# One layer of attention and feed-forward in fp32r parts: keys and values of all heads projected first and kept in HBM

## The chip, the cores and the metric
The kernel runs on one core of a Trainium2 chip. The metric is the device time of one execution in microseconds. The core has TensorE (matrix products into PSUM), VectorE (DVE), ScalarE (ACT), GpSimd (POOL) and SyncE (SP), which issues all transfers between HBM and on-chip memory here. Each engine works off its own list of instructions in order; semaphores order them against each other.

## The reference
```python
x = x + attn(layernorm(x), wq, wk, wv, wo)
x = x + ffn(layernorm(x), W_base, b_base, W_gate, W_thr, b_thr, A_w, B_w)
# attn: x is 2 x 512 tokens x 512; 32 query heads, 8 key/value heads of 128
q, k, v = rope(x @ wq), rope(x @ wk), x @ wv
scores = q @ k.T * 128**-0.5     # one key head serves 4 query heads
allowed = (j <= i) & (j > i - 128)
attn = softmax(where(allowed, scores, lowest)) @ v @ wo
# ffn: x @ W_base.T + b_base + 2 * sum_e w_e * (x @ A_e.T) @ B_e.T, w from a gate over 8 experts
```
The window is 128 tokens wide, so a block of 128 queries sees its own block of keys and the one before it.

## The kernel before
Every fp32 operand of a large product is kept as two parts, hi (ACT copies it to fp32r) and lo (DVE or POOL subtracts hi from the original); a product is three matmuls, hi*hi, hi*lo and lo*hi (`three`). A weight arrives in one of 4 raw buffers (`RAW`), ACT splits it (`weight_split`), POOL subtracts (`weight_low`), and SP loads into a raw buffer once its lower part was taken.

First the 8 blocks of x are normalised, transposed and split (`xT_hi`, `xT_lo`). Then come 64 slots (`SLOTS`), one for each query head of each batch, in units (`UNITS`, 16) of 4 heads that share one key/value head and one batch; unit u is group u // 2, batch u % 2. TensorE's order in slot s: the projection of head s+1 (`project_heads`); the transposes of probability block s-4 (`transpose_probs`; block i of a unit takes all 4 heads, and block 0 has no upper half); the scores of head s (`scores`); the output projection of block s-5; the product with the values of block s-4 (`probs_v`); then the side items (`side_projections`): with j = s % 4, the keys of the next unit at j = 1, and at j = 0 and 2 half of the values of two neighbouring groups for one batch, in even groups only. An item uses one of the two banks `pj_bank` that the heads use too. So of 8 slots those of an even group have three items in four, those of an odd group one.

ACT's order in a slot: split of the output (`o_split`), the side items' swap or split, normalising of the last head (`normalise`), swap of the next head's halves, weight splits, split of the probabilities (`pT_split`), exponentials, split of the next head, split of keys. DVE: inverse of the sums, lower part of the head (`q_low`), lower part of the output, side items, `q_cos`, `pT_low`, masks with row minimum, `q_add`, sum into the residual. POOL: normalising of two blocks, scaling and addition of keys (`k_rope`), weight parts, lower part of keys (`k_low`).

Keys and values of the current units stay on chip (`k_hi`, `k_lo`, `v_hi`, `v_lo`, 24 KB a partition), the probabilities of two units in `probs`, 32 KB. Three or four slots from the end the four weights of the feed-forward (`wb`) are loaded and split. The feed-forward follows: `down_and_gate`, `gates`, `base`, `lora`, `finish`.


## Time and profile before
| | |
|---|---|
| median of 3 runs | 744.71 us (744.12 to 747.02) |
| the profiled execution | 744.07 us |
| its span in the trace | 742.3 us |
| mean granted TensorE clock | 0.984 of 2.4 GHz |
| busy: TensorE, DVE, ACT, POOL | 96%, 66%, 64%, 39% |
| moved by transfers | 27.75 MB |

The span is the time between the first and last instruction of the trace; 1.8 us of the execution lie around it. Times in the rows are microseconds from the start of the span unless ns is written. Durations of matmuls overlap each other; the distance between their starts tells what one costs.

### The profile page before, as it was taken

Reading aid. Unit: us, or ns where it says so; the run is one execution under the profiler, and the core shown is the slowest. Engines: PE = TensorE matmul, PEld = TensorE weight load, DVE = VectorE, ACT = ScalarE, POOL = GpSimd, SP = SyncE. Lnnn points to the kernel's source line nnn. Section 1 sums busy time; section 2 is a strip of 40 time slices with the busy share of each in tenths; the row PEclk is TensorE's granted clock in tenths of the full one; section 3 lists DMA queues with packets and bytes.
Section 4 is the critical chain, followed back from the end, with each engine's and each line's share of the span. In section 5 each row is a group of like instructions: output and inputs, shape, how many; then the busy total and the mean of one; then the engine's idle time right before and its main releaser. Section 6 shows DMA issues by size and latency. Waiting matters only on the chain.

```text
span 742.3 us, 11449 instructions
## 1 busy us (share of the span) xinstructions
PE 712.6 (96%) x3872; PEld 608.0 (82%) x3872; DVE 488.2 (66%) x1222; ACT 478.3 (64%) x1185; POOL 288.6 (39%) x260
## 2 busy tenths in 40 slices
PE   7797999999999999999999999999999999989887
PEld 5686888888888888888888888888888888868665
DVE  6765666767576576777566676766765767688742
ACT  2686677767666677767666677776676677774200
POOL 6653425343332435343333435342424334344300
PEclk8998999999999999999999999999999999999989
DMA  7212011111011002110101111101011101000011
...
DMA packets 15609, 28.47 MB, mean 38 GB/s; under 512 B 1856, under 2 KB 2112, under 8 KB 15552
## 3 DMA queue, kind: packets, MB, share of 16 engines
q1 hardware_dynamic: 15552, 27.75, 12.6%
...
## 4 chain that ended last, share of the span: by engine, by line
PE 86%; ACT 5%; DVE 4%; POOL 3%; issue 1%; DMA 1%; SPq 0%; ACTq 0%; DVEq 0%
PE pj L349 11%; PE pj L347 11%; PE pj L348 11%; PE ob L347 8%; PE ob L348 7%; PE ob L349 7%; PE pv L347 4%; PE pv L349 4%; PE pv L348 4%; PE tl L430 3%; PE sc L347 3%; PE sc L348 2%; PE sc L349 2%; PE tu L436 2%; POOL wo_lo L747 2%; PE sc L416 2%
## 5 line engine op out<-in xcount | busy, mean ns | idle before, releaser
L644 ACT ACTIVATE probs<-probs,row_min 128x256 f32<-128x256 f32 (+1 forms) x256 | 120.4, 472 | 89.1 <-DVE row_min L879 88.9
L775 POOL TENSOR_TENSOR probs<-probs,inv_sum 128x512 f32<-128x512 f32 x64 | 87.3, 1363 | 164.5 <-DVE inv_sum L886 164.5
L861 DVE TENSOR_TENSOR rope_cos<-pj,cos_sb 128x512 f32<-128x512 f32 x64 | 44.3, 692 | 132.7 <-PE sc L349 101.5
L584 ACT ACTIVATE rope_sin<-pj 64x512 f32<-64x512 f32 x128 | 75.9, 593 | 48.6 <-PE pj L349 47.6
L347 PE MATMUL ob<-wo_hi,oT_hi 128*128 128x512 f32 x256 | 102.5, 400 | 2.0 <-POOL wo_lo L747 2.0
L348 PE MATMUL ob<-wo_lo,oT_hi 128*128 128x512 f32 x256 | 101.1, 395 | 0.0
L347 PE MATMUL pj<-xT_hi,wq_hi 128*128 128x512 f32 x256 | 100.1, 391 | 0.5 <-POOL wq_lo L747 0.5
L349 PE MATMUL ob<-wo_hi,oT_lo 128*128 128x512 f32 x256 | 100.3, 392 | 0.0
L349 PE MATMUL pj<-xT_hi,wq_lo 128*128 128x512 f32 x256 | 100.0, 390 | 0.0
L348 PE MATMUL pj<-xT_lo,wq_hi 128*128 128x512 f32 x256 | 99.8, 390 | 0.0
L879 DVE CUSTOM_DVE_ANT_0 probs<-sc,band_sb 128x256 f32<-128x256 f32 (+1 forms) x256 | 84.1, 385 | 0.0
L747 POOL TENSOR_TENSOR wo_lo<-raw,wo_hi 128x512 fp32r<-128x512 f32 x34 | 43.6, 1295 | 51.7 <-ACT wo_hi L584 51.7
L747 POOL TENSOR_TENSOR wq_lo<-raw,wq_hi 128x512 fp32r<-128x512 f32 x32 | 41.8, 1307 | 55.9 <-ACT wq_hi L584 55.9
L347 PEld LDWEIGHTS ob<-wo_hi,oT_hi 128*128 128x128 f32 x256 | 48.6, 190 | 14.6 <-POOL wo_lo L747 6.4
L347 PE MATMUL sc<-k_hi,q_hi 128*128 128x256 f32 x192 | 59.5, 310 | 0.0
L890 DVE TENSOR_TENSOR low_lo<-tl,low_hi 128x512 fp32r<-128x512 f32 x64 | 44.2, 690 | 22.5 <-ACT low_hi L584 22.5
L349 PEld LDWEIGHTS ob<-wo_hi,oT_lo 128*128 128x128 f32 x256 | 48.5, 190 | 10.8
L347 PEld LDWEIGHTS pj<-xT_hi,wq_hi 128*128 128x128 f32 x256 | 48.3, 189 | 10.3 <-POOL wq_lo L747 0.7
L349 PEld LDWEIGHTS pj<-xT_hi,wq_lo 128*128 128x128 f32 x256 | 48.0, 188 | 10.2
L348 PEld LDWEIGHTS pj<-xT_lo,wq_hi 128*128 128x128 f32 x256 | 48.3, 189 | 9.3
L348 PEld LDWEIGHTS ob<-wo_lo,oT_hi 128*128 128x128 f32 x256 | 48.6, 190 | 7.2
L349 PE MATMUL sc<-k_hi,q_lo 128*128 128x256 f32 x192 | 54.4, 283 | 0.0
...
## 6 DMA issues: line engine op xcount, KB each, us to landing
raw<-in_wq SPq DMA_DIRECT2D x32, 256.0 KB, 2.6
raw<-in_wo SPq DMA_DIRECT2D x32, 256.0 KB, 2.7
resid<-in_x SPq DMA_DIRECT2D x8, 256.0 KB, 6.0
raw<-in_wk SPq DMA_DIRECT2D x8, 256.0 KB, 2.6
raw<-in_wv SPq DMA_DIRECT2D x8, 256.0 KB, 2.6
layer_out<-probs SPq DMA_DIRECT2D x8, 256.0 KB, 2.0
raw<-in_w_base SPq DMA_DIRECT2D x4, 256.0 KB, 3.5
...
```

Of the source, the lines that this page charges most:

```text
L347: nc.tensor.matmul(dst, lhs[0], rhs[0], start=start, stop=False)
L348: nc.tensor.matmul(dst, lhs[0], rhs[1], start=False, stop=False)
L349: return nc.tensor.matmul(dst, lhs[1], rhs[0], start=False, stop=stop)
L416: nc.tensor.matmul(sc_bank[0][:, 0:P], rope_cos[:, 0:P], k_first[:, t, :], start=True, stop=True)
L430: mm = nc.tensor.transpose(tl_bank[:, tok(h)], probs[:, w % 2, i, h, own], eye_sb[:, :])
L584: return nc.scalar.activation(dst, src, ACT.Copy)
L644: last = nc.scalar.activation(e, e, ACT.Exp, bias=row_min[:, s % SMALL, i:i + 1], scale=-1.0, accum_out=row_sum[:, s % SMALL, i:i + 1])
L747: nc.gpsimd.tensor_tensor(lo, raw[:, at % RAW, :], f32(hi), ALU.subtract).then_inc(w_lo_ready, 1)
L775: nc.gpsimd.tensor_tensor(e, e, inv, ALU.mult).then_inc(probs_b_ready, 1)
L861: TT(rope_cos[:, :], pj_bank[TURN["q", s] % 2][:, :], cos_sb[:, :], ALU.mult).then_inc(proj_taken, 1)
L879: last = nc.vector.tensor_tensor_reduce(out=probs[:, u % 2, i, j, 0:w], in0=sc_bank[p][:, c0:c0 + w], in1=band_sb[:, 2 * P - w:2 * P], sca ...
L890: TT(low_lo[:, :], tl_bank[:, :], f32(low_hi[:, :]), ALU.subtract).then_inc(low_taken, 1)
```

## The change
The 16 key items and 16 values items are put into one order of 32 (`ITEMS`). Items 0 to 23 run ahead of the heads, in ticks, and the last 8 two by two in slots 0 to 3; head 0 is projected ahead of item 20. A values item now is one block of tokens for four groups (12 matmuls of 512 columns). Items use four banks of their own (those of `tl`, `tu`, `pv`, `ob`). DVE and ACT put the hi and lo parts into stage buffers (which lie in `pT`, `oT` and `stage`), SP stores them in HBM. Unit u's keys (0.59 MB with the first block in plain fp32) and values (0.52 MB) are loaded into one of two buffers a unit ahead. The addition of the rotated keys and their lower part move from POOL to DVE; the key's cosine product takes its scale in the same instruction (`scalar_tensor_tensor`). The probabilities have one buffer of 16 KB, of which odd units use the transposed order of tiles. All 8 value weights have buffers of their own; key weights use two buffers of the ring of `wo`. The order of loads at the start puts two value weights ahead of x block 3. The weights of the feed-forward are split in slots 48 to 53. Transposed y goes to `raw`, normalised y to three places.

```diff
+def items_in_order():
+
+    keys = [("k", u) for u in range(UNITS)]
+    values = [("v", n) for n in range(2 * BLOCKS)]
+    order = values[:QB]
+    for n in range(QB):
+        k, v = keys[QB * n:], values[QB + 3 * n:]
+        order += [k[0], k[1], v[0], k[2], v[1], k[3], v[2]] if n < QB - 1 else [k[0], k[1], v[0], k[2], k[3], v[1], v[2]]
+    return order
+
+
+ITEMS = items_in_order()
+ITEM = {what: n for n, what in enumerate(ITEMS)}
+
+TICKS = 24
+FIRST_HEAD = 20
+IN_SLOTS = [[24, 25], [26, 27], [28, 29], [30, 31]]
+
+
+def items_at(tick):
+    if tick < TICKS:
+        return [tick]
+    return IN_SLOTS[tick - TICKS] if tick - TICKS < len(IN_SLOTS) else []
...
+    order = [("wv", 0, -1), ("wv", 1, -1), ("wv", 2, -1), ("wv", 3, -1), ("wk", 0, 1), ("wk", 1, 3), ("wv", 4, 4),
+             ("wv", 5, 6), ("wk", 2, 7), ("wv", 6, 8), ("wv", 7, 9), ("wk", 3, 10), ("wq", 0, 13), ("wk", 4, 14),
+             ("wq", 1, 16), ("wk", 5, 17), ("wq", 2, 20), ("wk", 6, 21), ("wk", 7, TICKS), ("wq", 3, TICKS + 1)]
...
+            add = add + [("wb", (0, 2, 3, 5).index(f))]
...
+        def tile(u, i, j):
+
+            return probs[:, i, j, :] if u % 2 == 0 else probs[:, j, i, :]
...
+            def store_item(n):
+                kind, number = ITEMS[n]
+                if kind == "v":
+                    sp.wait_ge(item_taken, n + 1)
+                    sp.dma_start(values_dram[number].rearrange("p a h n -> p a (h n)"), f32(v_stage[number % VS]))\
+                        .then_inc(v_out[number % VS], 16)
+                else:
+                    sp.wait_ge(k_lo_ready, number + 1)
+                    sp.dma_start(keys_dram[number], f32(k_stage[number % 2])).then_inc(k_out[number % 2], 16)
+                    sp.wait_ge(k_first_ready, number + 1)
+                    sp.dma_start(first_dram[number], first_stage[:, number % 2, :]).then_inc(k_out[number % 2], 16)
+
+            def load_keys(u):
+                sp.wait_ge(k_out[u % 2], 32 * (u // 2 + 1))
+                if u >= 2:
+                    sp.wait_ge(scores_done, 8 * (u - 1))
+                sp.dma_start(f32(k_sb[:, u % 2, :, :]), keys_dram[u]).then_inc(k_in[u % 2], 16)
+                sp.dma_start(k_first[:, u % 2, :], first_dram[u]).then_inc(k_in[u % 2], 16)
+
+            def load_values(u):
+                g, t = group_of(u), batch_of(u)
+                n = g // QB * BLOCKS + t * QB
+                for number in range(n + 1, n + QB):
+                    sp.wait_ge(v_out[number % VS], 16 * (number // VS + 1))
+                if u >= 2:
+                    sp.wait_ge(pv_done, QB * (u - 1))
+                for part in range(2):
+                    sp.dma_start(f32(v_sb[:, u % 2, part, :, :]),
+                                 values_dram[n:n + QB, :, part, g % QB, :].rearrange("i p n -> p i n"))\
+                        .then_inc(v_in[u % 2], 16)
...
             load_x(0)
             load_x(1)
             sp.dma_start(eye_sb[:, :], eye[:, :]).then_inc(eye_in, 16)
             load_x(2)
-            load_x(3)
             load_weight(0)
             load_weight(1)
+            load_x(3)
+            load_weight(2)
+            load_weight(3)
+            for b in range(QB, BLOCKS):
+                load_x(b)
             sp.dma_start(cos_sb[:, :], cos_t[:, :]).then_inc(rope_tables_in, 16)
             sp.dma_start(sin_sb[:, :], sin_t[:, :]).then_inc(rope_tables_in, 16)
-            for b in range(QB, BLOCKS):
-                load_x(b)
-            load_weight(2)
-            load_weight(3)
             sp.dma_start(band_sb[:, :], band[:, :]).then_inc(tables_in, 16)
             sp.dma_start(ag_sb[:, :], a_gate[:, :]).then_inc(tables_in, 16)
             sp.dma_start(bt_sb[:, :], b_thr[:, :]).then_inc(tables_in, 16)
-            for at in range(RAW, len(WEIGHTS)):
-                if WEIGHTS[at][0] == "wb" and WEIGHTS[at][1] == 0:
-                    sp.wait_ge(k_lo_ready, UNITS)
-                    sp.dma_start(bl_sb[:, :], b_lora[:, :]).then_inc(lora_bias_in, 16)
-                    sp.dma_start(bb_sb[:, :], b_base[:, :]).then_inc(lora_bias_in, 16)
-                load_weight(at)
+            for at in weights_at(-1):
+                load_weight(at + RAW)
+            for tick in range(TICKS + SLOTS):
+                if tick >= 2:
+                    for n in items_at(tick - 2):
+                        store_item(n)
+                for at in weights_at(tick):
+                    if at + RAW < len(WEIGHTS):
+                        load_weight(at + RAW)
+                if tick in (8, 9):
+                    load_keys(tick - 8)
+                if tick in (18, 19):
+                    load_values(tick - 18)
+                s = tick - TICKS
+                if s >= PER_GROUP and s % PER_GROUP == 0:
+                    if s // PER_GROUP + 1 < UNITS:
+                        load_keys(s // PER_GROUP + 1)
+                if s >= 2 * PER_GROUP and s % PER_GROUP == 0:
+                    load_values(s // PER_GROUP)
...
+            def first_values():
+
+                for b in range(QB):
+                    if b == 0:
+                        transpose_x(0)
+                        transpose_x(1)
+                        pe.wait_ge(w_hi_ready, NTH["wv", 3] + 1)
+                    for part, x_part in enumerate((xT_hi, xT_lo)):
+                        pe.wait_ge(xT_lo_ready if part else xT_hi_ready, b + 1)
+                        for c in range(KT):
+                            nc.tensor.matmul(item_bank[b][:, :], x_part[:, c, tok(b)], wv_hi[:, 0:QB, tok(c)],
+                                             start=(part == 0 and c == 0), stop=False)
+                    if b < 2:
+                        transpose_x(b + 2)
+                pe.wait_ge(w_lo_ready, NTH["wv", 3] + 1)
+                for b in range(QB):
                     for c in range(KT):
-                        mm = nc.tensor.matmul(pj_bank[0][:, :], w[:, tok(c)], x_part[:, c, cols(0)],
-                                              start=(n == 0 and c == 0), stop=(n == 2 and c == KT - 1))
-                mm.then_inc(proj_done, 1)
-
-            def project_heads(kind, number):
-
-                n = TURN[kind, number]
-                if kind == "q":
-                    u, j = unit_of(number), number % PER_GROUP
-                    w_hi, w_lo = wq_hi[:, j, :], wq_lo[:, j, :]
-                    pe.wait_ge(w_lo_ready, NTH["wq", group_of(u) * PER_GROUP + j] + 1)
+                        mm = nc.tensor.matmul(item_bank[b][:, :], xT_hi[:, c, tok(b)], wv_lo[:, 0:QB, tok(c)],
+                                              start=False, stop=(c == KT - 1))
+                    mm.then_inc(item_done, 1)
+                    transpose_x(QB + b)
...
+            def project_item(n):
+
+                kind, number = ITEMS[n]
+                wait(pe, item_taken, n - 3)
+                if kind == "k":
+                    g, t = group_of(number), batch_of(number)
+                    pe.wait_ge(w_lo_ready, NTH["wk", g] + 1)
+                    pe.wait_ge(xT_lo_ready, (t + 1) * QB)
+                    w = weight_parts("wk", g)
+                    for c in range(KT):
+                        mm = three(item_bank[n % 4][:, :], (w[0][:, tok(c)], w[1][:, tok(c)]),
+                                   (xT_hi[:, c, cols(t)], xT_lo[:, c, cols(t)]), c == 0, c == KT - 1)
                 else:
-                    u = number
-                    w_hi, w_lo = wk_hi[:, :], wk_lo[:, :]
-                    pe.wait_ge(w_lo_ready, NTH["wk", group_of(u)] + 1)
+                    half, b = divmod(number, BLOCKS)
+                    groups = slice(half * QB, (half + 1) * QB)
+                    pe.wait_ge(xT_lo_ready, b + 1)
+                    pe.wait_ge(w_lo_ready, NTH["wv", half * QB + 3] + 1)
+                    for c in range(KT):
+                        mm = three(item_bank[n % 4][:, :], (xT_hi[:, c, tok(b)], xT_lo[:, c, tok(b)]),
+                                   (wv_hi[:, groups, tok(c)], wv_lo[:, groups, tok(c)]), c == 0, c == KT - 1)
+                mm.then_inc(item_done, 1)
...
+            first_values()
+            for n in range(QB, TICKS):
+                if n == FIRST_HEAD:
+                    project_head(0)
+                project_item(n)
...
+                for n in items_at(TICKS + s):
+                    project_item(n)
...
+            for n in range(QB):
+                x_split(QB + n)
+                for at in weights_at(n):
+                    weight_split(at)
+                if n:
+                    take_item(n - 1)
+            take_item(QB - 1)
+            for n in range(QB, TICKS):
+                for at in weights_at(n):
+                    weight_split(at)
+                take_item(n)
+                split_item(n - 2)
+                if n == FIRST_HEAD:
+                    swap(0)
+                if n == FIRST_HEAD + 2:
+                    q_split(0)
+            split_item(TICKS - 2)
+            split_item(TICKS - 1)
...
+            def k_scale(u):
                 pool.wait_ge(k_swapped, u + 1)
-                nc.gpsimd.tensor_tensor(k_sin[:, :], k_sin[:, :], sin_sb[:, :], ALU.mult).then_inc(k_scaled, 1)
-                pool.wait_ge(k_scaled, u + 1)
-                pool.wait_ge(proj_taken, TURN["k", u] + 1)
-                nc.gpsimd.tensor_tensor(k_rot[:, :], k_rot[:, :], k_sin[:, :], ALU.add).then_inc(k_added, 1)
-
-            def k_low(u):
-                t = batch_of(u)
-                pool.wait_ge(k_hi_ready, u + 1)
-                nc.gpsimd.tensor_tensor(k_lo[:, cols(t)], k_rot[:, :], f32(k_hi[:, cols(t)]), ALU.subtract)
-                nc.gpsimd.tensor_copy(k_first[:, t, :], k_rot[:, 0:P]).then_inc(k_lo_ready, 1)
+                nc.gpsimd.tensor_tensor(k_sin[:, u % 2, :], k_sin[:, u % 2, :], sin_sb[:, :], ALU.mult)\
+                    .then_inc(k_scaled, 1)
...
+            for n in range(TICKS):
+                for at in weights_at(n):
+                    weight_low(at)
+                scale_item(n)
+                if n >= QB + 1:
+                    first_of_item(n - 1)
...
+                nc.vector.scalar_tensor_tensor(k_rot[:, u % 2, :], item_bank[n % 4][:, :], -SM_SCALE, cos_sb[:, :], ALU.mult,
+                                               ALU.mult).then_inc(item_taken, 1)
+
+            def v_low(n):
+                dve.wait_ge(v_hi_ready, n + 1)
+                TT(v_stage[n % VS][:, 1, :], item_bank[ITEM["v", n] % 4][:, :], f32(v_stage[n % VS][:, 0, :]), ALU.subtract)\
+                    .then_inc(item_taken, 1)
...
+            def add_item(n):
+                kind, u = ITEMS[n]
+                if kind == "k":
+                    dve.wait_ge(item_taken, n + 1)
+                    dve.wait_ge(k_scaled, u + 1)
+                    TT(k_rot[:, u % 2, :], k_rot[:, u % 2, :], k_sin[:, u % 2, :], ALU.add).then_inc(k_added, 1)
+
+            def low_item(n):
+                kind, u = ITEMS[n]
+                if kind == "k":
+                    dve.wait_ge(k_hi_ready, u + 1)
+                    TT(k_stage[u % 2][:, 1, :], k_rot[:, u % 2, :], f32(k_stage[u % 2][:, 0, :]), ALU.subtract)\
+                        .then_inc(k_lo_ready, 1)
...
+            for n in range(QB, TICKS):
+                low_item(n - 3)
+                take_item(n)
+                add_item(n - 1)
+                if n == FIRST_HEAD:
+                    q_cos(0)
+                if n == FIRST_HEAD + 1:
+                    q_add(0)
+            add_item(TICKS - 1)
...
+                for n in range(TICKS - 3, TICKS) if s == 0 else items_at(TICKS + s - 2) if s > 1 else []:
+                    low_item(n)
+                if s:
+                    for n in items_at(TICKS + s - 1):
+                        take_item(n)
...
+                if s:
+                    for n in items_at(TICKS + s - 1):
+                        add_item(n)
```

## Rows read from the trace of the kernel before
**Rows 1.** The page's busy times: engine, us, share of the span, instructions.
```profile
PE 712.6 (96%) x3872; PEld 608.0 (82%) x3872; DVE 488.2 (66%) x1222; ACT 478.3 (64%) x1185; POOL 288.6 (39%) x260
```
**Rows 2.** Stretches: from:to, length, busy times (instructions), TensorE's granted clock, DMA share, GB/s.
```profile
0.00:13.20 13.20, 7.72 (x40) 6.46 (x40) 8.01 (x15) 4.82 (x7) 7.06 (x17) 0.96 0.84 286
13.20:24.20 11.00, 10.34 (x40) 8.12 (x40) 8.74 (x16) 3.90 (x7) 8.54 (x12) 0.74 0.23 81
24.20:52.70 28.50, 25.02 (x153) 22.14 (x153) 19.88 (x49) 22.09 (x55) 15.74 (x15) 1.00 0.20 57
52.70:68.50 15.80, 10.88 (x57) 9.49 (x56) 11.21 (x28) 11.56 (x31) 9.72 (x8) 0.78 0.31 83
...
298.00:628.00 330.00, 328.90 (x1817) 283.32 (x1817) 218.29 (x565) 230.91 (x582) 126.53 (x102) 1.00 0.12 33
```
**Rows 3.** TensorE's timeline, start: start, length, what, [idle before, who ended it].
```profile
13.24 2.08 PE L368 MATMUL pj<-xT_hi,wk_hi 128*128 128x512 f32 x4 [0.69 <-ACT xT_hi L584]
...
30.70 0.49 PE L416 MATMUL sc<-k_first,rope_cos 128*128 128x128 f32 x2 [3.47 <-DVE q_lo L871]
...
59.07 0.65 PE L430 MATMUL tl<-eye_sb,probs 128*128 128x128 f32 x4 [3.46 <-ACT probs L653]
...
63.28 0.76 PE L347 MATMUL pv<-low_hi,v_hi 128*128 128x512 f32 x1 [1.46 <-DVE low_lo L890]
```
**Rows 4.** TensorE's timeline, slot 32: first matmul of each piece.
```profile
340.18 0.39 PE L347 MATMUL pj<-xT_hi,wq_hi 128*128 128x512 f32 x1
...
342.90 0.60 PE L430 MATMUL tl<-eye_sb,probs 128*128 128x128 f32 x4
343.34 0.39 PE L416 MATMUL sc<-k_first,rope_cos 128*128 128x128 f32 x2
...
344.64 0.40 PE L347 MATMUL ob<-wo_hi,oT_hi 128*128 128x512 f32 x1
...
347.38 0.39 PE L347 MATMUL pv<-low_hi,v_hi 128*128 128x512 f32 x1
...
348.06 0.28 PE L347 MATMUL pj<-wv_hi,xT_hi 128*128 128x256 f32 x1
...
350.94 0.40 PE L347 MATMUL pj<-xT_hi,wq_hi 128*128 128x512 f32 x1
```
**Rows 5.** SP's timeline: issue of the ninth transfer.
```profile
4.47 0.43 SPq L324 DMA_DIRECT2D sin_sb<-in_sin_t  x1
```
**Rows 6.** Transfers by line: count, KB each, median us from issue to landing.
```profile
layer_out<-probs SPq DMA_DIRECT2D x8, 256.0 KB, 2.0
...
sin_sb<-in_sin_t SPq DMA_DIRECT2D x1, 256.0 KB, 6.2
```
**Rows 7.** Groups by form: busy us, mean ns | idle before, who ended it.
```profile
L584 ACT ACTIVATE rope_sin<-pj 64x512 f32<-64x512 f32 x128 | 75.9, 593 | 48.6 <-PE pj L349 47.6
...
L747 POOL TENSOR_TENSOR wq_lo<-raw,wq_hi 128x512 fp32r<-128x512 f32 x32 | 41.8, 1307 | 55.9 <-ACT wq_hi L584 55.9
...
L850 DVE TENSOR_TENSOR k_rot<-pj,cos_key 128x512 f32<-128x512 f32 x16 | 11.1, 692 | 28.6 <-ACT k_sin L626 28.4
```
**Rows 8.** TensorE's timeline: first matmul of slot 58 and of slot 61.
```profile
610.45 0.39 PE L347 MATMUL pj<-xT_hi,wq_hi 128*128 128x512 f32 x1
...
636.33 0.39 PE L347 MATMUL pj<-xT_hi,wq_hi 128*128 128x512 f32 x1
```
**Rows 9.** ACT's timeline, slot 32: normalising of head 31.
```profile
341.46 0.79 ACT L653 ACTIVATE probs<-probs,inv_sum 128x128 f32<-128x128 f32 x2
```
**Rows 10.** ACT's timeline, slot 62: two of the feed-forward's weights.
```profile
651.27 1.15 ACT L584 ACTIVATE wo_hi<-raw 128x512 fp32r<-128x512 f32 x2
```
**Rows 11.** TensorE's timeline, slot 63: scores of head 63.
```profile
659.11 0.49 PE L416 MATMUL sc<-k_first,rope_cos 128*128 128x128 f32 x2 [2.28 <-DVE q_lo L871]
```
**Rows 12.** The stretch around slot 63, columns as in rows 2.
```profile
655.00:672.00 17.00, 13.78 (x70) 11.31 (x69) 14.50 (x34) 10.49 (x31) 5.44 (x7) 0.90 0.00 1
```
**Rows 13.** DVE's timeline: lower part of head 0, beside two weight parts on POOL.
```profile
28.90 1.75 DVE L871 TENSOR_TENSOR q_lo<-rope_cos,q_hi 128x512 fp32r<-128x512 f32 x1 [1.19 <-POOL band_sb L789]
```

429 lines of the change are left out of this document (196 added, 233 removed).

## The prediction
> **What bounds the kernel now.** I read the page's busy times first: TensorE is busy for 96% of the span [rows 1]. That alone doesn't say that TensorE sets the end, so I read the same thing by stage. Between 298 and 628 us it works for 328.9 of 330 us; before 68.5 us it does not: 0 to 13.2 us holds little but warm-up, and 24.2 to 52.7 and 52.7 to 68.5 have 3.5 and 4.9 us of idle in them [rows 2]. TensorE's own timeline names the waits: scores of head 0 stand 3.47 us, the first transposes of probabilities 3.46 us, the first product with the values 1.46 us [rows 3]. So in the loop only fewer TensorE instructions, or shorter ones, help; in the first 70 us more work to put between waits helps.
>
> **What a slot is made of.** The start of one piece to the start of the next, not the mean duration (matmuls overlap), is the price. In slot 32: projection of a head 340.18 to 342.90 = 2.72 us (12 matmuls, 0.227 each), four transposes 0.44, scores 1.30, output projection 2.74, three matmuls with the values 0.68, a values item of 24 narrow matmuls 348.06 to 350.94 = 2.88 [rows 4]. A key item is 12 wide ones, 2.72.
>
> **Terms of the sum.**
> (1) *Items.* The same multiply-adds are done. Keys: 12 wide matmuls before and after. Values: 24 of 256 columns (2.88) become 12 of 512 columns (2.72), so 16 items give 16 x 0.16 = 2.6 us. That gain is contained in the accounts below.
> (2) *Start.* Today the first keys begin at 13.24, behind all four x blocks [rows 3]. The new first product wants x block 0 and the upper parts of four value weights. The last of these is the ninth transfer, as the sine table is today, with the same bytes ahead: issued at 4.47, landed 6.2 later = 10.7 [rows 5, 6]; one ACT split of about 0.6, so TensorE starts at 11.3. The granted clock is 0.96 over 0 to 13.2 and 0.74 over 13.2 to 24.2 [rows 2]: 1.1 and 5.7 us at the 1.2 GHz level, one stretch from 12.1 to 18.9, after TensorE had done little but transposes since 6. The new start is idle just before too, so I keep that stretch. Four items (48 x 0.227 = 10.9) and six sets of transposes (2.6) are 13.5 us at full speed; 0.8 + 6.8/2 = 4.2 are done by 18.9, the rest ends at 28.2.
> (3) *Projections ahead of the heads.* 20 items and head 0's projection: 21 x 2.72 = 57.1, to 85.3. This holds if no other engine is slower than 2.72 us per item. In a cycle of 7 items (4 of keys, 3 of values, 19.1 us of TensorE) and some 5.5 weights, with 0.59 for each half of ACT's swap and for a split of its own, 0.69 for a DVE pass and 1.3 for a POOL pass [rows 7]: ACT 4 x 3 x 0.59 + 3 x 0.59 + 5.5 x 0.59 = 12.1; DVE 4 x 3 x 0.69 + 3 x 0.69 = 10.3; POOL 4 x 1.3 + 4 copies of a quarter (0.3) + 5.5 x 1.3 = 13.6. All fit, and with four banks TensorE may run three items ahead. The new k_cos is a three-operand form that isn't in the trace: between 0.69 (nearest) and twice that; 4 x 0.69 more still fits.
> (4) *Slots 0 to 3* now hold two items each: 2.72 + 1.30 + 5.44 = 9.46, four of them 37.8; slot 4: 2.72 + 0.44 + 1.30 + 0.68 = 5.1. Without a wait slot 5 would start at 128.3.
> (5) *New waits.* In slot 0 the lower part of head 0 (q_low) now stands on DVE behind the addition of the last key: after the item's end come swap 1.2, POOL's scaling 1.3, addition 0.7, q_low 0.7, with signals 4.2; TensorE is there after 2.72: 1.5 us idle. In slot 4 TensorE reaches the first product with values after 4.5 us; ACT, free some 1.1 us into the slot, does normalise 0.8, two value splits 1.2, the swap 1.2, two weight splits 1.25 and the probabilities' split 0.6, then DVE 0.7 = 6.8: 2.3 us idle (1.46 today). The 3.46 us wait at 59.07 goes: between the scores of head 3 and the transposes lie two items and a head, 8.2 us, where 9.0 + 2.72 - 4.9 = 6.8 did in slots without items. What is late next there is ACT by about 0.8 us of slack. Slot 5 starts at 132.1.
> (6) *Compare.* Today slot 5 starts at 68.5 with 14 key and 13 value items still in the loop: 14 x 2.72 + 13 x 2.88 = 75.5, together 144.0. Gain 11.9 us.
> (7) *Loop without filler.* After an item is removed a slot should be 9.0 (7.9 where the unit's first block is transposed). Slots 58 to 60 have none and take 25.88 us from 610.45 to 636.33, that is 9.0 + 9.0 + 7.9, without idle [rows 8]. What covers the waits is thin: in slot 32, after a slot without an item, ACT ends normalising at 342.25, TensorE transposes at 342.90 [rows 4, 9]: 0.65 us, paid if it goes wrong in 15 units = 1 to 10 us. I take 0, as three such slots in a row show no drift. The two-weight slots keep their small wait.
> (8) *Probabilities in one buffer* cost nothing: tiles of the next unit are written by heads whose scores TensorE issues behind the transposes that read them.
> (9) *Round trip.* Per unit 0.59 MB of keys and 0.52 of values go out and in. SP's waits are for work of earlier items; behind SP's stores stand weight loads, which have four buffers and are issued a tick or two later than possible, harmless at 2.72 us per tick. A store lands in 2.0 us for 256 KB [rows 6]; twice the size and a load behind it stay within a unit of 35 us. Until item 21 is stored 11 of each kind (12.2 MB), 16 weights (4.2) and the first two units' loads (2.2) move in 62 us, 300 GB/s; the start moved 286 GB/s at a share of 0.84 [rows 2], so 340 at full share. It fits with 12% to spare.
> (10) *End.* The four base weights leave slots 61 and 62, where ACT's two splits each stand on the chain (1.15 us at 651.27), and the scores of head 63 wait 2.28 us [rows 10, 11]. Without them about 0.3 remains: 2.0. The granted clock of 0.90 over 655 to 672 is 3.4 us at the 1.2 GHz level, behind that wait: 1.7 more [rows 12]. Together 3.7. The rest of the end is as it was.
>
> **Sum.** 11.9 + 3.7 = 15.6 us; the profiled execution's 744.07 (span 742.3; 1.8 around it; the median of three is 744.71) gives 728.5. The unpriced small things of (3), (5) and (7) pull upwards: I say 729.
>
> **A rule that speaks against it.** The addition and the lower part of keys move from POOL to DVE and read two SBUF operands each. The trace shows such a pass at 1.75 us instead of 0.69 with POOL at work beside it [rows 13]. The Trainium skill, "SBUF — State Buffer", "Who interferes with whom", says that a VectorE instruction with two SBUF inputs and a GpSimd instruction that reads SBUF block each other for their whole length. By that rule the figures below for the first rival hold; without it, 0.
>
> **Rivals.** (A) DVE or POOL paces the projections: if each of a cycle's 8 two-operand passes waits for a whole POOL pass of 1.3 us, DVE needs 10.3 + 10.4 = 20.7 against 19.1, +1.6 per 7 items, about +5 over 20, and up to 2 more in slots 0 to 4: 731 to 737. For: the 1.75. Against: POOL reads only 70% of the time, and three items of lead absorb single waits. (B) Slot 4 doesn't heal: ACT's lag makes the transposes wait too and the clock falls to the 1.2 GHz level as over 52.7 to 68.5 (granted 0.78, 7 us) [rows 2]: 2 + 3 = +5, 734. Against: 24.2 to 52.7 held 3.47 us idle at 1.00. (C) Better: the low stretch at the start goes (3.4) and both waits of (5) (3.8): 721. (D) Slower: the loop loses its cover. If ACT's chain (swap, splits, masks, exponentials, normalising) is really 9.5 and not below 9.0, the items had been hiding it: 59 slots x 0.5 = 29, 758. It decides from 0.26 us per slot; against it stand the three slots of [rows 8]. Its relative: transfers drain at 200 GB/s, not 340: 18.6 MB need 93 us for 62, +30, again 758. (E) The change doesn't do what it says: waits of the projections for landed stores eat the gain, 742 to 747.
>
> **Chances.** Forecast (725 to 731) 0.50, A 0.18, B 0.10, C 0.08, D 0.08, E 0.06. The range 721 to 738 leaves D, E and a little of A out, about 0.2. A measurement of this kernel can tell about 0.5% from no change: faster by over 0.5% 0.87, within 0.05, slower 0.08.
>
> **What would show it.** Right: TensorE's first wide matmul near 11.3; the first head's scores near 88 to 90; slots 5 to 60 at 9.0 and 7.9 with no idle but wo_lo's; slot 5 near 132; no 2.28 us wait near the end. Wrong: DVE passes of over 1 us on most keys and item starts over 2.9 apart (A), a clock below 1.0 near 125 us (B), full share of the transfers during the projections, idle before transposes in each unit's first slot (D).

## The result and the profile after

The changed kernel takes 732.16 us (median of 4 runs, 732.13 to 732.46), against 745.48 for the kernel before on the same chip: ratio 0.9831, 95% interval 0.9814 to 0.9848. The profiled execution took 732.13 us with a span of 730.3. The forecast was 729.0, range 721 to 738. By the two spans (742.3 and 730.3) 12.0 us were gained, where the sum had 15.6. The transfers moved 63.41 MB, for 27.75.

The page's busy times, to be read against [rows 1]: TensorE has 192 instructions less and is busy for 97% of the span; DVE has taken over passes of POOL.
```profile
PE 707.3 (97%) x3680; PEld 596.9 (82%) x3680; DVE 513.0 (70%) x1254; ACT 477.2 (65%) x1185; POOL 257.1 (35%) x227
```
Stretches, columns as in [rows 2], cut where the stages of the new kernel begin, from the first wide matmul: first items, items ahead of the heads, slots 0 to 3, slot 4, slot 5, slots 6 to 60.
```profile
11.50:28.20 16.70, 16.65 (x73) 13.57 (x74) 9.92 (x20) 4.37 (x8) 10.44 (x14) 0.82 0.38 129
28.20:85.30 57.10, 57.10 (x252) 47.28 (x253) 40.45 (x47) 34.41 (x59) 35.88 (x34) 1.00 0.82 285
85.30:124.90 39.60, 38.16 (x189) 32.12 (x188) 28.80 (x71) 29.17 (x72) 18.86 (x19) 1.00 0.47 162
124.90:132.90 8.00, 5.45 (x32) 4.59 (x31) 5.83 (x14) 6.47 (x15) 3.73 (x4) 1.00 0.49 166
132.90:144.20 11.30, 10.87 (x50) 8.83 (x49) 6.45 (x17) 6.06 (x17) 1.67 (x2) 0.85 0.58 203
144.20:627.30 483.10, 481.38 (x2599) 411.54 (x2598) 349.67 (x927) 356.95 (x931) 157.42 (x112) 1.00 0.20 63
```
From 28.2 to 85.3 TensorE is never idle, with the transfers busy for 0.82 of the time. What is left of the waits is in the two rows of slots 4 and 5, and in slot 5 the granted clock is 0.85: over 11.3 us that is 3.4 us at the 1.2 GHz level.

TensorE's timeline: the first wide matmul, the first item behind the first four, slot 0, its scores, slot 4's product with the values, slot 5, its product, slot 61, and the two waits at the end of the heads.
```profile
11.55 2.07 PE L430 MATMUL tl<-wv_hi,xT_hi 128*128 128x512 f32 x4 [3.58 <-ACT wv_hi L650]
...
28.09 0.47 PE L409 MATMUL tl<-xT_hi,wo_hi 128*128 128x512 f32 x1
...
85.33 0.39 PE L409 MATMUL pj<-xT_hi,wq_hi 128*128 128x512 f32 x1
...
89.64 0.49 PE L484 MATMUL sc<-k_first,rope_cos 128*128 128x128 f32 x2 [1.44 <-DVE q_lo L988]
...
132.10 0.47 PE L409 MATMUL pv<-pT,v_sb 128*128 128x512 f32 x1 [2.55 <-DVE pT L1007]
...
132.87 0.40 PE L409 MATMUL pj<-xT_hi,wq_hi 128*128 128x512 f32 x1
...
143.40 0.50 PE L409 MATMUL pv<-pT,v_sb 128*128 128x512 f32 x1 [0.43 <-DVE pT L1010]
...
627.27 0.39 PE L409 MATMUL pj<-xT_hi,wq_hi 128*128 128x512 f32 x1
...
648.10 0.49 PE L484 MATMUL sc<-k_first,rope_cos 128*128 128x128 f32 x2 [0.73 <-DVE q_lo L988]
...
655.63 0.55 PE L500 MATMUL tl<-eye_sb,probs 128*128 128x128 f32 x3 [1.42 <-ACT probs L728]
```
Slot 61 began at 636.33 before [rows 8], so 9.06 of the 12.0 us lie ahead of it; from slot 61 to the end of the span it was 105.97 us and is 103.03, which are the other 2.94. Against [rows 11] the wait for q_lo at the end is 0.73 and not 2.28, and the stretch of [rows 12] now has a granted clock of 1.00:
```profile
655.00:672.00 17.00, 16.37 (x94) 14.20 (x95) 14.96 (x22) 7.35 (x15) 7.08 (x9) 1.00 0.01 1
```
Slot 5 takes 11.33 us and not 9.0. ACT's timeline says what its product with the values waited for:
```profile
142.02 0.60 ACT L650 ACTIVATE pT<-tu 128x512 fp32r<-128x512 f32 x1 [2.80 <-DMA values<-pT]
```
The upper half of pT was the stage of the last values item until its store had landed. SP's timeline says why that was so late:
```profile
131.08 1.55 SPq L329 DMA_DIRECT2D raw<-in_wq  x2
133.56 0.33 SPq L329 DMA_DIRECT2D raw<-in_wo  x1
133.99 0.37 SPq L347 DMA_DIRECT2D k_sb<-keys  x1
...
134.88 1.96 SPq L335 DMA_DIRECT2D values<-stage  x1
136.89 0.43 SPq L335 DMA_DIRECT2D values<-pT  x1
```
The item's data were ready at 128.5, by DVE's timeline (first fence). Its store stands in SP's program behind the weight loads of slot 4, which wait until POOL has freed their raw buffers at 132.3 and 133.5 (second), and behind the keys of unit 2: 8.4 us late, in a queue that issued nothing from 128.8 to 131.1. From its issue to ACT's start at 142.02 it took another 5.1 us; the median of the eleven stores of this kind is 4.1.
```profile
127.83 0.68 DVE L951 TENSOR_TENSOR pT<-ob,pT 128x512 fp32r<-128x512 f32 x1
```
```profile
129.79 2.49 POOL L837 TENSOR_TENSOR wo_lo<-raw,wo_hi 128x512 fp32r<-128x512 f32 x2 [4.27 <-ACT wo_hi L650]
132.24 1.29 POOL L837 TENSOR_TENSOR wq_lo<-raw,wq_hi 128x512 fp32r<-128x512 f32 x1
```

The groups by form of the passes that the prediction's rule speaks of (line 966, the addition, and line 972, the lower part) and of the new three-operand form:
```profile
L966 DVE TENSOR_TENSOR k_rot<-k_rot,k_sin 128x512 f32<-128x512 f32 x16 | 17.4, 1090 | 2.4 <-POOL k_sin L849 2.3
L972 DVE TENSOR_TENSOR oT<-k_rot,oT 128x512 fp32r<-128x512 f32 x16 | 14.1, 889 | 1.2 <-ACT oT L650 1.2
L946 DVE SCALAR_TENSOR_TENSOR k_rot<-tu,cos_sb 128x512 f32<-128x512 f32 x5 | 3.5, 692 | 3.4 <-ACT k_sin L689 3.4
```

### The profile page after: what moved, and what is told of

It reads as the page before. It is cut to its first block, busy times and chain, and to the rows that moved or that the text cites. A ratio compares the mean times of both kernels' runs of the same rounds, so it can differ in the third digit from the quotient of the medians.

```text
span 730.3 us, 11252 instructions
## 1 busy us (share of the span) xinstructions
PE 707.3 (97%) x3680; PEld 596.9 (82%) x3680; DVE 513.0 (70%) x1254; ACT 477.2 (65%) x1185; POOL 257.1 (35%) x227
## 3 DMA queue, kind: packets, MB, share of 16 engines
q1 hardware_dynamic: 43968, 63.41, 26.3%
## 4 chain that ended last, share of the span: by engine, by line
PE 87%; POOL 3%; ACT 3%; DVE 3%; DMA 1%; issue 1%; SPq 1%; ACTq 0%; DVEq 0%
PE ob L409 8%; PE pj L411 8%; PE pj L409 8%; PE pj L410 8%; PE ob L410 8%; PE ob L411 8%; PE pv L409 4%; PE pv L411 4%; PE pv L410 4%; PE tl L500 3%; POOL wo_lo L837 3%; PE sc L409 3%; PE sc L410 3%; PE sc L411 3%; PE tu L506 2%; PE sc L484 2%
## 5 line engine op out<-in xcount | busy, mean ns | idle before, releaser
L869 POOL TENSOR_TENSOR probs<-probs,inv_sum 128x512 f32<-128x512 f32 x64 | 93.9, 1467 | 235.1 <-DVE inv_sum L1003 235.1
L409 PE MATMUL ob<-wo_hi,oT 128*128 128x512 f32 x256 | 101.9, 398 | 2.0 <-POOL wo_lo L837 2.0
L410 PE MATMUL ob<-wo_lo,oT 128*128 128x512 f32 x256 | 100.4, 392 | 0.0
L411 PE MATMUL ob<-wo_hi,oT 128*128 128x512 f32 x256 | 99.7, 389 | 0.0
L837 POOL TENSOR_TENSOR wo_lo<-raw,wo_hi 128x512 fp32r<-128x512 f32 x40 | 51.9, 1307 | 56.5 <-ACT wo_hi L650 56.5
L409 PEld LDWEIGHTS ob<-wo_hi,oT 128*128 128x128 f32 x256 | 48.2, 188 | 14.5 <-POOL wo_lo L837 6.5
L409 PE MATMUL sc<-k_sb,q_hi 128*128 128x256 f32 x192 | 59.3, 309 | 0.0
L1007 DVE TENSOR_TENSOR pT<-tl,pT 128x512 fp32r<-128x512 f32 x64 | 44.0, 688 | 18.7 <-ACT pT L650 18.7
L410 PEld LDWEIGHTS pj<-xT_lo,wq_hi 128*128 128x128 f32 x256 | 48.5, 189 | 10.2
L411 PEld LDWEIGHTS pj<-xT_hi,wq_lo 128*128 128x128 f32 x256 | 48.4, 189 | 10.2
L411 PEld LDWEIGHTS ob<-wo_hi,oT 128*128 128x128 f32 x256 | 48.1, 188 | 10.6
L409 PEld LDWEIGHTS pj<-xT_hi,wq_hi 128*128 128x128 f32 x256 | 48.4, 189 | 10.1
L410 PEld LDWEIGHTS ob<-wo_lo,oT 128*128 128x128 f32 x256 | 48.4, 189 | 7.1
L411 PE MATMUL sc<-k_sb,q_lo 128*128 128x256 f32 x192 | 54.0, 281 | 0.0
```

Of the source, the lines that this page charges most:

```text
L409: nc.tensor.matmul(dst, lhs[0], rhs[0], start=start, stop=False)
L410: nc.tensor.matmul(dst, lhs[0], rhs[1], start=False, stop=False)
L411: return nc.tensor.matmul(dst, lhs[1], rhs[0], start=False, stop=stop)
L837: nc.gpsimd.tensor_tensor(lo, raw[:, at % RAW, :], f32(hi), ALU.subtract).then_inc(w_lo_ready, 1)
L869: nc.gpsimd.tensor_tensor(e, e, inv, ALU.mult).then_inc(probs_b_ready, 1)
L1007: TT(low_lo, tl_bank[:, :], f32(low_hi), ALU.subtract).then_inc(low_taken, 1)
```

## The experiments

Each number below is from one profiled execution, unless a median is given. The granted clock falls at the start of every run for either 3.4 or 6.8 us, with nearly the same program ahead of it: up to 1.7 us until slot 0. The first wide matmul comes at 10.7 to 11.6. So effects are read within slots, not from the span alone.

| kernel | span | slot 0 starts | slots 0 to 5 | slot 6 starts | slot 61 to the end |
|---|---|---|---|---|---|
| changed kernel | 730.3 | 85.33 | 58.87 | 144.20 | 103.03 |
| all items ahead | 736.1 | 106.28 | 43.72 | 150.00 | 103.13 |
| narrow values | 730.2 | 84.92 | 58.71 | 143.63 | 103.54 |
| base weights late | 733.5 | 83.52 | 59.53 | 143.05 | 107.39 |
| keys on POOL | 741.0 | 91.98 | 62.82 | 154.80 | 103.10 |
| more stores | 736.4 | 83.31 | 64.90 | 148.21 | 103.94 |
| head 0 first | 727.3 | 83.40 | 57.81 | 141.21 | 103.02 |
| store first | 728.6 | 84.24 | 58.15 | 142.39 | 103.14 |
| low first | 730.8 | 84.13 | 59.41 | 143.54 | 104.23 |
| both of these | 726.7 | 83.71 | 56.29 | 140.00 | 103.75 |
| wo first | 725.8 | 84.38 | 59.78 | 144.16 | 102.39 |
| combination | 724.1 | 84.00 | 55.50 | 139.50 | 105.37 |
| combination, end kept | 721.3 | 83.73 | 55.52 | 139.25 | 102.81 |

**All items ahead.** What does it bring that eight items stay in slots 0 to 3?
```diff
-TICKS = 24
+TICKS = 32
-IN_SLOTS = [[24, 25], [26, 27], [28, 29], [30, 31]]
+IN_SLOTS = []
```


> All 32 items run ahead of the heads, none in slots 0 to 3; the same instructions otherwise. Theory (the gain is work put between waits that TensorE otherwise stands through): slots 0 to 3 fall from 9.5 to about 5 us, not to the 4.0 us of work they hold, slot 4 waits for probabilities again, and the clock may fall to 1.2 GHz: slot 5 starts at 139 to 145 instead of 132.9, span 737 to 743. Rival (the gain came from projecting ahead as such, or from wider matmuls): span stays at 730 to 731.

Slot 6 starts 5.8 us later and the span is 5.8 longer. TensorE's timeline shows what the items had covered: the scores in slots 1 to 3 now wait for q_lo by 2.41 (shown), 0.95 and 1.83 us, and slot 4 for pT as before.
```profile
115.60 0.80 PE L484 MATMUL sc<-k_first,rope_cos 128*128 128x128 f32 x2 [2.41 <-DVE q_lo L988]
...
138.62 0.47 PE L409 MATMUL pv<-pT,v_sb 128*128 128x512 f32 x1 [2.37 <-DVE pT L1007]
```
```profile
114.00:144.00 30.00, 23.24 (x102) 19.14 (x103) 20.36 (x55) 22.99 (x63) 11.48 (x10) 0.83 0.19 54
```
Two things make up the loss. The listed waits of slots 0 to 5 are 7.56 us in place of 4.42. And the granted clock is 0.83 over the 30 us from 114 on (last fence), 10.2 us at the 1.2 GHz level, where the changed kernel has 3.4: that is 3.4 us more. TensorE's start, 0.7 earlier here, takes some of it back. The same instructions, put between the waits, are worth 5.8 us: that part of the gain comes of order alone, and more than half of it is the clock.

**Narrow values.** The value items as 24 matmuls of 256 columns, as before.
```diff
-                    for c in range(KT):
-                        mm = three(item_bank[n % 4][:, :], ...
+                    for a in range(2):
+                        pair = slice(half * QB + 2 * a, half * QB + 2 * a + 2)
+                        for c in range(KT):
+                            mm = three(item_bank[n % 4][:, a * 2 * D:(a + 1) * 2 * D], ...
```


> The 12 values items behind the first four are made with 24 matmuls of 256 columns, as before the change, instead of 12 of 512. Theory (a values item costs 2.88 narrow and 2.72 wide): 12 x 0.16 = 1.9 us more, span 732.2. Rival (the wider instruction is a large part of the gain, or none): 734 or more, or 730.3.

TensorE's timeline, first matmul of a values item, of the keys item behind it and of the next values item:
```profile
51.38 0.28 PE L409 MATMUL tu<-wv_hi,xT_hi 128*128 128x256 f32 x1
...
54.25 0.40 PE L409 MATMUL pv<-xT_hi,wo_hi 128*128 128x512 f32 x1
...
56.99 0.28 PE L409 MATMUL ob<-wv_hi,xT_hi 128*128 128x256 f32 x1
```
A narrow item takes 2.87 us and the wide one behind it 2.74; with wide items all are 2.72 apart. That is 0.17 for each pair, 2.0 for the 12 items, as term (1) had it. The span shows nothing of it (730.2): item 4 started 1.84 us earlier here (26.25), the clock at the start having been low for 3.4 us and not 6.8, and slot 5 had no wait of TensorE and took 10.61 us in place of 11.33, while the end took 0.5 more.

**Base weights late.** The feed-forward's base weights back in slots 61 and 62.
```diff
-        if g == KV_HEADS - 2 and f in (0, 2, 3, 5):
-            add = add + [("wb", (0, 2, 3, 5).index(f))]
+        if SLOTS - 3 <= s < SLOTS - 1:
+            add = add + [("wb", 2 * (s - SLOTS + 3)), ("wb", 2 * (s - SLOTS + 3) + 1)]
```


> The four weights of the feed-forward are split in slots 61 and 62 again. Theory (they made the scores of head 63 wait 2.28 us before the change and 0.73 after, and the clock fell behind that wait): wait near 2.3 again, a stretch at 1.2 GHz behind it, 1.6 + 1.7 = 3.3 us more from the start of slot 61 to the end, span 733 to 734. Rival (the end's gain came from elsewhere): same end.

The end takes 4.36 us more. TensorE's timeline and a stretch of the end:
```profile
648.89 0.49 PE L484 MATMUL sc<-k_first,rope_cos 128*128 128x128 f32 x2 [2.28 <-DVE q_lo L988]
...
657.53 0.66 PE L500 MATMUL tl<-eye_sb,probs 128*128 128x128 f32 x4 [0.94 <-ACT probs L728]
```
```profile
648.00:658.00 10.00, 8.18 (x38) 6.76 (x38) 8.51 (x22) 6.52 (x19) 3.59 (x6) 0.83 0.00 0
```
The waits of before are back, 2.28 and 0.94 for 0.73 and 1.42 (+1.07), and 0.17 of 10 us, 1.7, is lost to the clock behind the first: 2.8, the size of term (10)'s gain. The remaining 1.6 lie in the feed-forward, where the low stretch was 10.2 us long here and 6.8 in the changed kernel; that this follows from the edit was not shown, and in low first it was 10.2 us long too.

**Keys on POOL.** The addition and the lower part of the keys back on POOL, the rest as changed.
```diff
                 if kind == "k":
                     k_scale(number)
+                    pool.wait_ge(k_scaled, number + 1)
+                    pool.wait_ge(item_taken, n + 1)
+                    nc.gpsimd.tensor_tensor(k_rot[:, number % 2, :], k_rot[:, number % 2, :], k_sin[:, number % 2, :],
+                                            ALU.add).then_inc(k_added, 1)
...
-                low_item(n - 3)
                 take_item(n)
-                add_item(n - 1)
```


> Addition and lower part of the keys go back from DVE to POOL. Theory (POOL then needs 13.6 + 8 x 1.3 = 24 us for a cycle of 7 items against TensorE's 19.1, three items of lead absorb some): TensorE waits for item banks, head 0's slot starts 6 to 14 us later than 85.3, span 736 to 744. Rival (POOL is off the path as it was before the change): 730.

```profile
50.00:70.00 20.00, 15.30 (x68) 12.15 (x66) 2.79 (x5) 8.10 (x14) 16.17 (x16) 0.98 0.73 258
```
```profile
69.94 0.80 PE L409 MATMUL pv<-xT_hi,wo_hi 128*128 128x512 f32 x1 [4.70 <-DVE k_rot L961]
...
98.74 0.49 PE L484 MATMUL sc<-k_first,rope_cos 128*128 128x128 f32 x2 [3.88 <-DVE q_lo L1003]
```
In the stretch (first fence) POOL is busy for 16.2 of 20 us and DVE for 2.8; TensorE's timeline (second) shows the projections standing 4.70 us and head 0's scores 3.88. The span is 10.7 us longer, so 89% of the gain of 12.0 hangs on the move to DVE, the one step against which the rule spoke. The clock has a part in it: around these two waits it is 0.87 over 65 to 104, 10.1 us at the 1.2 GHz level; the changed kernel has none there, but 3.4 us in slot 5, where this one has none. DVE's passes did become longer, as the groups of the result show; but DVE had the time for them and POOL had not.

**More stores.** 256 KB more to HBM in each of ticks 4 to 23, 5.2 MB.
```diff
             for tick in range(TICKS + SLOTS):
+                if 4 <= tick < TICKS:
+                    sp.wait_ge(rope_tables_in, 16 * 2)
+                    sp.dma_start(scratch_dram[tick], cos_sb[:, :]).then_inc(scratch_out, 16)
```


> One more store of 256 KB to unused HBM in each of the ticks 4 to 23, 5.2 MB. Theory (the round trip uses 285 GB/s at a DMA share of 0.82, 348 full, so 12 to 18% is to spare): 18.6 + 5.2 MB need 68 us, over the 57 to 62 there are: share near 1.0, and the start of slot 0 moves by 3 to 8 us, span 733 to 738. Rival (much room left, or the stages' buffers hide it): below 1 us, 731.

```profile
50.00:92.00 42.00, 38.50 (x171) 31.98 (x169) 29.30 (x36) 23.12 (x40) 20.52 (x22) 0.97 1.04 381
```
```profile
86.69 0.63 ACT L656 ACTIVATE oT<-k_rot 128x512 fp32r<-128x512 f32 x1 [1.48 <-DMA first_keys<-first_stage]
...
89.41 0.63 ACT L656 ACTIVATE oT<-k_rot 128x512 fp32r<-128x512 f32 x1 [2.09 <-DMA first_keys<-first_stage]
```
Slot 0 starts no later (83.31): the lead of the buffers lasts to that point, with the transfers at a share of 1.04 from 50 to 92 us (first fence). Then ACT's key splits wait for stores (second fence, its timeline), head 0's q_lo stands behind them, its scores wait 3.50 us, and slot 0 takes 16.09 us. Of the 4.9 us more in slot 0 some 3.4 are the clock, 0.79 over these 16.09. So 6.1 us are lost, at another place than a later slot 0. The transfers of the changed kernel (285 GB/s at 0.82) fit, and 381 GB/s at full share is more than the 340 that step (9) worked out.

**Head 0 first.** DVE's q_low(0) ahead of the addition of the last key.
```diff
+            q_low(0)
             add_item(TICKS - 1)
...
-                if s < SLOTS:
+                if 0 < s < SLOTS:
                     q_low(s)
```


> DVE makes the lower part of head 0 before it adds the last early key, not after. Theory (the 1.44 us wait for the scores of head 0 at 89.64 is only this order): the wait is gone, slot 5 starts near 131.4 instead of 132.87, span 728.9 instead of 730.3. Rival (the engines behind are as late as before, the wait moves to slot 4): idle in slot 4 grows from 2.55 to about 4, span 730.3.

Slot 0 takes 10.33 us and not 11.18, its wait is 0.58 and not 1.44: 0.85 of the expected 1.4. 0.58 is left because q_lo itself took 1.37 us here with POOL's scaling beside it, and 0.69 in the changed kernel. The wait in slot 4 stays at 2.55, so the rival that it grows is out.

**Store first.** The two last values items stored ahead of SP's loads of slot 4.
```diff
-                if tick >= 2:
-                    for n in items_at(tick - 2):
+                if tick >= 2 and tick != TICKS + 5:
+                    for n in items_at(tick - 2) + ([30, 31] if tick == TICKS + 4 else []):
```


> SP stores the last two values items in slot 4 ahead of that slot's weight and key loads, not in slot 5 behind them. ACT's 2.8 us wait for the store in slot 5 should be gone in either theory. Theory A (the fall of the granted clock at 134 us comes from the 2.55 us idle in slot 4): the clock falls all the same, slot 5 shrinks from 11.3 only to about 10.7, span 729.7. Theory B (the late store costs all of slot 5's excess): slot 5 is 9.0 at full clock, span 728.0.

SP's timeline, ACT's, and the stretch of slot 5:
```profile
128.79 0.45 SPq L335 DMA_DIRECT2D values<-pT  x1
```
```profile
137.54 0.60 ACT L650 ACTIVATE pT<-tl 128x512 fp32r<-128x512 f32 x1
138.03 0.59 ACT L650 ACTIVATE pT<-tu 128x512 fp32r<-128x512 f32 x1
```
```profile
131.78:142.39 10.61, 10.61 (x50) 8.89 (x49) 8.08 (x21) 7.69 (x24) 1.69 (x2) 0.84 0.42 142
```
The store goes out 8.1 us earlier (7.0 when counted from the start of slot 5), ACT's split of the upper half stands right behind that of the lower, slot 5 has no idle; yet it takes 10.61 and not 9.0, all of it the clock: 0.16 of 10.61 is 1.7. So two causes were in slot 5's 2.33 us: the late store (0.72 here; in other runs with the late store the wait went from none, in narrow values, to 1.34, in wo first, and slot 5 from 10.61 to 12.25) and a low clock behind slot 4's wait.

**Low first, and both.** ACT's and DVE's split of head 0's probabilities ahead of the swap of head 5, in slot 4.
```diff
+                if s == 4:
+                    pT_split(0)
                 if s + 1 < SLOTS:
                     swap(s + 1)
...
+                if s == 4:
+                    pT_low(0)
                 if s + 1 < SLOTS:
                     q_cos(s + 1)
...
```


> In slot 4 ACT and DVE split the transposed probabilities before they turn to head 5, so the product with the values need not wait 2.55 us. Stores as in the changed kernel. Theory A: idle at 132.1 gone, clock at 1.00 there; but the late store still lands at 142.0, so TensorE, 2.5 us earlier, waits about 3 us for the upper part in slot 5: slot 6 starts at 144.0 as before, span 730 (within 1). Rival (the store was never on the path): span 726.

> Both edits of the two kernels before together. Theory: idle of slot 4 (2.55) and the excess of slot 5 (2.33: 0.43 idle, half-speed stretch and what follows) both go, slot 6 starts near 139.3, span 725.5, time 727.3; more than the sum of the two alone. Rival (each alone gives its part, they add): span 727.0 or more.

TensorE's timeline with low first alone:
```profile
134.92 0.62 PE L484 MATMUL sc<-k_first,rope_cos 128*128 128x128 f32 x2 [1.83 <-DVE q_lo L990]
...
142.74 0.50 PE L409 MATMUL pv<-pT,v_sb 128*128 128x512 f32 x1 [1.26 <-DVE pT L1012]
```
Slot 4 falls from 7.94 to 5.61 us, but slot 5 grows to 14.20: the swap of head 5 has moved back, so its scores wait 1.83, and TensorE arrives at the late store earlier. Alone the edit loses 0.54 us over slots 0 to 5, the store's edit gains 0.72, both gain 2.58: each had been the cover of the other's wait. With both the clock stays at 1.00 in slot 5 of the profiled execution. The expected 4.8 were not reached: of slot 4's 2.55 us, 1.83 came back as the wait for q_lo. The profiled execution is the fastest of four (728.50 to 731.49, median 730.02); the mean granted clock is 0.993 in it and 0.988 to 0.991 in the others, of which there is no trace. The ratio to the kernel before is 0.9811 [0.9778, 0.9843], which isn't told apart from the changed kernel's 0.9831 [0.9814, 0.9848]. So the 2.58 stands for one execution, and that the two edits help each other in all of them is not shown.

**wo first.** Of the two output weights of slots 8g + 5, the first is split ahead of the swap.
```diff
+                early = weights_at(TICKS + s)[:1] if s >= 8 and s % 8 == 5 else []
+                for at in early:
+                    weight_split(at)
                 if s + 1 < SLOTS:
                     swap(s + 1)
-                for at in weights_at(TICKS + s):
+                for at in weights_at(TICKS + s)[len(early):]:
```


> In each slot 8g+5 ACT splits the first of the two output weights before it swaps head s+1, while it would wait for TensorE, instead of behind the swap. Theory (those slots take 9.63 and not 9.0 us, seven times, because POOL's lower part comes 0.3 us late and TensorE restarts cold in its queue): all slots 9.0, span 4.4 us less than 730.3, near 726. Rival (ACT's chain is then the bound, as it has only 0.3 us of slack in such a slot): slots 8g+6 wait for q_lo instead, no gain.

The seven slots with two weights (six of them between 6 and 60, and slot 61) fall from 9.62 to 9.00, and their listed wait of 0.28 or 0.29 is gone. 7 x 0.63 = 4.4, and the span is 4.5 shorter (slots 0 to 5 take 0.9 more here, and slot 0 starts 0.95 earlier). The prediction had left these as they were.

**The combination.** Head 0 first, store first, low first, wo first; the first four wo weights split among the items; and q_low of head 63 ahead of DVE's moments of block 2.
```diff
-             ("wq", 1, 16), ("wk", 5, 17), ("wq", 2, 20), ("wk", 6, 21), ...
+             ("wo", 1, 15), ("wq", 1, 16), ("wk", 5, 17), ("wo", 2, 18), ("wq", 2, 20), ("wk", 6, 21), ("wo", 3, 22), ...
...
+                if s == SLOTS - 2:
+                    q_low(s + 1)
                 if s - 5 >= LAST_R:
```


> All edits together: head 0's lower part first, the last stores first in slot 4, probabilities' split first in slot 4, the first four output weights split during the ticks, wo first in the slots 8g+5, and at the end the lower part of head 63 ahead of the moments. Theory: 0.9 (slot 0) + 2.6 (slots 4 and 5) + 1.2 (the new 1.83 us wait for q_lo in slot 5 shrinks by the two weight splits) + 4.4 + 0.7 = 9.8 us off 730.3: span 720.5, time 722.3. Rival (waits come back elsewhere, the low clock stretches too): 725 or more.

The median is 726.15 us (5 executions), ratio to the kernel before 0.9755 [0.9742, 0.9768], 3.9 above what was expected. Slots 6 to 60 did as wo first had told (3.8 us less). Slots 0 to 5 gained 3.4 of the expected 4.7: slot 0 takes 11.19 us, so head 0 first brings nothing here. And the end takes 105.37 us, 3.0 more than with wo first. TensorE's timeline and a stretch there:
```profile
646.73 0.68 PE L501 MATMUL tl<-eye_sb,probs 128*128 128x128 f32 x4 [2.17 <-ACT probs L729]
```
```profile
640.00:655.00 15.00, 12.83 (x64) 10.50 (x63) 11.85 (x25) 8.09 (x22) 5.51 (x8) 0.89 0.00 1
```
The wait for q_lo (0.73) is gone and the one for the probabilities is 2.17 and not 1.42: the masks of head 63 stand behind other DVE work, so scores that come earlier don't make them earlier. The sum of the waits is the same; but the clock, 1.00 with the two short ones, is 0.89 over 15 us with the long one: 1.7 us. About as much again lies in the feed-forward, where the low stretch was 10.2 us long and with wo first 6.8.

**The combination, end kept.** The same without the edit for head 63.


> All edits of the combination except the one at the end: head 0's lower part first, the two late stores first, head 0's upper split first in slot 4, the four first wo weights split among the projections, the first of two wo weights split ahead of the swap; q_low of head 63 stands again where the changed kernel has it. The combination with it came to a span of 724.1 us: up to slot 61 it was 8.5 us ahead of the changed kernel, but from there to the end it took 105.4 us and not 102.4 as in the run with wo first. Theory: moving q_low(63) forward only joins the waits of 0.73 and 1.42 us to one of 2.17 us (the masks of head 63 stand behind the same DVE passes as before), and behind that wait the clock is granted half for 3.41 us, +1.7; the rest, 1.7, is the low stretch at the FFN, 10.24 us long instead of 6.83. So without the edit the two waits 0.7 and 1.4 are back, no low clock at the end of the heads, slot 61 to the end 102.4: span 721 (722.8 if the FFN's low stretch is 10.24 us again), median of times about 723.5 to 725. Rival: the shortfall is chance of the clock's phase and not of this edit: then the end takes 105 again and the span is 724. Slot 0 to slot 6 take 55.5 us as in the combination, with one wait of about 1.0 for q_lo in slot 5.

```profile
638.69 0.49 PE L485 MATMUL sc<-k_first,rope_cos 128*128 128x128 f32 x2 [0.74 <-DVE q_lo L994]
...
646.24 0.66 PE L501 MATMUL tl<-eye_sb,probs 128*128 128x128 f32 x4 [1.43 <-ACT probs L729]
```
```profile
640.00:655.00 15.00, 13.57 (x76) 11.43 (x74) 13.48 (x28) 8.09 (x21) 5.67 (x8) 1.00 0.00 1
```
Both waits are back (TensorE's timeline), the clock is 1.00 again (the stretch), the low stretch of the feed-forward is 6.8 us long, the end takes 102.81 and the span is 721.3, as expected. The median is 723.30 us (722.52 to 724.08, 5 executions), ratio 0.9716 [0.9695, 0.9737]: 8.9 us below the changed kernel by medians, and the best version found. It isn't chance of one execution: the mean granted clock is 0.991 to 0.993 in all five and 0.986 to 0.988 in all five of the combination, and the intervals of the two ratios do not meet.

In this kernel head 0 first has lost its effect: slot 0 takes 11.21 us. DVE's timelines show why; here, and with head 0 first alone:
```profile
82.49 1.59 DVE L990 TENSOR_TENSOR rope_cos<-rope_cos,rope_sin 128x512 f32<-128x512 f32 x1
```
```profile
82.16 0.69 DVE L984 TENSOR_TENSOR rope_cos<-rope_cos,rope_sin 128x512 f32<-128x512 f32 x1
...
85.44 1.37 DVE L988 TENSOR_TENSOR q_lo<-rope_cos,q_hi 128x512 fp32r<-128x512 f32 x1
```
The added wo weight of tick 22 has its lower part on POOL from 81.79 to 83.53, beside DVE's addition for head 0: 1.59 us for 0.69. The Trainium skill, "SBUF — State Buffer", "Who interferes with whom", says that a VectorE instruction with two SBUF inputs contends with a GpSimd instruction that reads SBUF; here the trace agrees, 0.9 us on the path of head 0.

## Why the prediction was right, and where it missed

| step | forecast | measured |
|---|---|---|
| (2) first wide matmul | 11.3 | 11.55 |
| (2) four items done | 28.2 | 28.09 |
| (3) slot 0 starts | 85.3 | 85.33 |
| (4), (5) slots 0 to 3 | 37.8 + 1.5 | 39.60 (wait 1.44) |
| (5) slot 4 | 5.1 + 2.3 | 7.94 (wait 2.55) |
| (5) slot 5 starts | 132.1 | 132.87 |
| (7) slot 5 | 9.0 | 11.33 |
| (6) gain ahead of slot 61 | 11.9 | 9.06 |
| (10) gain at the end | 3.7 | 2.94 |

The 3.6 us between 15.6 and 12.0 are 0.77 + 2.33 + 0.76 - 0.26, from the rows of this table and the point on the items below.

- **Start, (2), and projections, (3): right.** In the start two small misses cancel: TensorE came 0.25 late, but of the 6.8 us of low clock only some 6.0 lay behind its first wide matmul (0.18 of 16.7, doubled), not all. Then 21 pieces of 2.72 us without a wait. k_cos costs 0.692 us, the lower of its two bounds.
- **Slots 0 to 4, (4) and (5): both new waits were where and nearly as long as worked out** (1.44 for 1.5, 2.55 for 2.3), and the 3.46 us wait of before is gone. Two things make the 0.77. Not counted was what a wait costs beyond its listed idle time, below. And the idle of slot 4 is 0.25 longer than worked out: step (5) put two weight splits on ACT ahead of the probabilities' split, and there are three, as POOL's rows of the result show (two wo, one wq).
- **Slot 5: the miss, 2.33 us, in two steps.** Step (9) said that SP's order was harmless; it looked at loads behind stores and not at a store behind loads. It was harmless among the ticks of 2.72 us; in slots of 8 to 9.5 us, with loads that wait for raw buffers, the last store fell 8.4 us behind, and "a tick or two later than possible" was right in ticks and wrong in time. Store first gives it 0.7 us here. And step (5) priced slot 4's wait at its idle time alone, while step (10) had counted 1.7 us of clock behind a wait of 2.28 at the end: the same price was due here. Store first shows it alone: 1.6 us without any idle.
- **Rival B, slot 4 doesn't heal,** had this mechanism at 2 + 3 us; it came at 2.3 in all, without the wait of the transposes that B named.
- **Rival A, DVE paces the projections: did not happen,** although half of its sign did: most additions took over 1 us, but items stayed 2.72 apart. The passes did lengthen beside POOL: the addition at 48.81 began 0.14 us after a POOL pass had begun, ended 0.55 us after that pass had ended, and took 1.70. But not every pass meets one. The 17 passes between 36 and 75 us took 21.4 us where 0.69 each would be 11.7, so 0.57 more each; that makes 4.6 for the 8 of a cycle where A had 10.4, and DVE's 10.3 + 4.6 stay below the 19.1. Keys on POOL shows the alternative at +10.7 us.
- **The loop, (7): right.** Slots 6 to 60 are 9.0 and 7.9, 483.07 us; six of them have two weights, 9.62. Rival D's loss of cover did not come.
- **Rival C** had the low stretch at the start gone and both waits too: no run had both. The stretch was 3.4 us for 6.8 in nine of the twelve experiments, 1.7 us of the 3.4 that C counted on.
- **Items, (1): right in size,** 0.17 per item for 0.16, by narrow values. The 13 in the loop also slowed the piece behind each by about 0.02 before, which would be the 0.26 in favour of the change; this is worked out, no run isolates it.
- **Round trip, (9): right in capacity.** 40 us at full share were absorbed ahead of the heads; only then do stores set the pace.
- **End, (10): mis-sized by 0.76.** The forecast took 0.3 for what remains of the wait for q_lo, it is 0.73; and the wait for the probabilities grew from 0.94 to 1.42, which the step did not look at. These two make 0.9. The clock's 1.7 came as said.

Ordered by size, the gain of 12.0 us rests on POOL's relief (10.7 if undone), on the eight items between the first heads' waits (5.8), on the end (2.9) and on wide value items (about 2); their sum is more than the whole. They overlap; that undoing one makes the others' cover too thin is argued and was not run.
